# Layer normalisations of a fused network: the variance from two accumulating products in place of an addition and one product

### What does this kernel compute?

```python
def _layernorm(x, axis=-1, eps=1e-05):
    m = jnp.mean(x, axis=axis, keepdims=True)
    v = jnp.var(x, axis=axis, keepdims=True)
    return (x - m) / jnp.sqrt(v + eps)
...
            ms = jnp.mean(jnp.square(x), axis=-1, keepdims=True)
            return x * jax.lax.rsqrt(ms + EPS) * g
...
    h = h + _L0_attn_ref(_layernorm(h, axis=-1), ...)
    h = h + _L0_ffn_ref(_layernorm(h, axis=-1), ...)
    h = h + _L1_attn_ref(_layernorm(h, axis=-1), ...)
```

### What does the change do?

The variance of a tile of tokens is formed by two products that accumulate in one column of the accumulation memory, one for each squared half. They wait for the squaring itself. GpSimd's addition, its semaphore and GpSimd's part in the norms are gone; the squares are no longer overwritten.

```diff
-        self.sq_summed = sc.sem(tag + "_sq_summed")
...
         def variance(i):
-            pe.wait_ge(self.sq_summed, i + 1)
+            pe.wait_ge(self.squared, i + 1)
             if i >= 2:
                 pe.wait_ge(self.std_ready, i - 1)
             for t in range(self.tiles):
                 at = i * self.w + t * self.tile
-                mm = nc.tensor.matmul(self.ps[0:self.tile, 6 + i % 2, t:t + 1], self.sq[:, 0, at:at + self.tile],
-                                      self.avg[:, 0:1], start=True, stop=True)
+                for k in range(KD):
+                    mm = nc.tensor.matmul(self.ps[0:self.tile, 6 + i % 2, t:t + 1], self.sq[:, k, at:at + self.tile],
+                                          self.avg[:, 0:1], start=(k == 0), stop=(k == KD - 1))
             mm.then_inc(self.var_ready, 1)
...
-    def gpsimd(self, nc, pool):
-
-        with nc.gpsimd.Fori(0, self.n) as i:
-            pool.wait_ge(self.squared, i + 1)
-            nc.gpsimd.tensor_tensor(self.at(self.sq, 0, i), self.at(self.sq, 0, i), self.at(self.sq, 1, i),
-                                    ALU.add).then_inc(self.sq_summed, 1)
...
-            ln.gpsimd(nc, pool)
...
-        @block.gpsimd
-        def _(pool):
-            ln.gpsimd(nc, pool)
```

### What did one profiled run look like?

How to read it: one execution, slowest core, us unless ns; L and a number is a source line. 1 busy time by engine, 2 the same in 40 slices (tenths; PEclk the granted TensorE clock), 3 DMA queues, 4 the chain that set the end, 5 groups by cost and what they waited for, 6 DMA issues and landing times. The chain is left out here.

```text
span 3306.7 us, 35956 instructions
## 1 busy us (share of the span) xinstructions
PE 2555.8 (77%) x12068; PEld 1671.6 (51%) x12068; DVE 1335.4 (40%) x2188; ACT 872.0 (26%) x1652; POOL 501.8 (15%) x531
## 2 busy tenths in 40 slices
PE   4999796677665553879878946778779787679996
PEld 3444344455553432645456535556556544456664
DVE  4777204456443434422233233454442433332222
ACT  1555211332122220451123312222223211212221
POOL 3110003233220000100003531000000000012222
PEclk6999897788876776889979966878778798679998
DMA  3000001000011101000021220000000000421113
GB/s 67 1 1 1 26 0 24 1 1 1 1 55 39 32 19 47 0 19 19 0 100 28 80 82 29 1 0 0 0 10 21 0 0 0 162 105 34 34 31 95
DMA packets 52630, 96.57 MB, mean 29 GB/s; under 512 B 18691, under 2 KB 35835, under 8 KB 50854
## 3 DMA queue, kind: packets, MB, share of 16 engines
q1 hardware_dynamic: 33960, 58.63, 5.5%
q0 software_dynamic: 15296, 27.34, 3.2%
q10 hardware_dynamic: 3256, 9.00, 0.9%
HBM read 72.14 MB, written 22.80 MB: 29 GB/s over the span
## 5 line engine op out<-in xcount | busy, mean ns | idle before, releaser
L593 PE MATMUL m_ps<-m_w,m_xt 128*128 (+1 forms) x744 | 293.0, 534 | 0.4 <-issue 0.4
L942 DVE TENSOR_TENSOR m_hid<-m_act_g,m_ps 128x229 f32<-128x229 f32 (+1 forms) x168 | 64.5, 384 | 380.8 <-ACT m_act_g L762 380.8
L627 PE MATMUL m_ps<-m_w,m_ht 114*128 (+2 forms) x744 | 182.4, 386 | 10.3 <-ACT m_y L783 10.0
L593 PEld LDWEIGHTS m_ps<-m_w,m_xt 128*128 128x128 f32 (+1 forms) x744 | 134.1, 191 | 101.1 <-issue 85.4
L2588 DVE TENSOR_REDUCE ta_mx<-ta_ps_s 128x2 f32<-128x1024 f32 x128 | 150.7, 1219 | 48.6 <-PE ta_ps_s L2431 48.6
L627 PEld LDWEIGHTS m_ps<-m_w,m_ht 114*128 114x128 f32 (+2 forms) x744 | 133.8, 191 | 31.5 <-issue 16.3
L2546 ACT ACTIVATE ta_pt<-ta_ps_s 128x1024 f32<-128x1024 f32 x128 | 124.6, 1023 | 67.4 <-PE ta_ps_s L2447 66.6
L699 POOL DMA_INDIRECT s_y<-m_y,m_slot x84 | 82.5, 982 | 324.1 <-ACT m_y L783 308.1
L762 ACT ACTIVATE m_act_g<-m_ps 128x229 f32<-128x229 f32 (+2 forms) x186 | 65.6, 353 | 174.4 <-PE m_ps L593 174.1
L2116 ACT ACTIVATE q_pt<-q_ps_s 128x768 f32<-128x768 f32 (+2 forms) x96 | 55.2, 579 | 195.3 <-PE q_ps_s L2037 174.2
L2167 DVE TENSOR_REDUCE q_mx<-q_ps_s 128x2 f32<-128x256 f32 (+2 forms) x96 | 73.0, 787 | 76.8 <-PE q_ps_s L2037 66.6
(11 more groups left out here) (719 smaller groups left out, 5580.3 us busy)
## 6 DMA issues: line engine op xcount, KB each, us to landing
m_w<-in_m_w SPq DMA_DIRECT2D x8, 2144.0 KB, 8.5
m_w<-in_m_w SPq DMA_DIRECT2D x1, 5120.0 KB, 16.1
f0e_w<-in_f_w SPq DMA_DIRECT2D x27, 128.0 KB, 2.1
f0e_gate<-s_gate SPq DMA_DIRECT2D x9, 256.0 KB, 3.3
tx_w<-in_L_txt_w SPq DMA_DIRECT2D x2, 1024.0 KB, 6.2
s_extra<-f0r_zero SPq DMA_DIRECT2D x1, 2016.0 KB
s_rows<-f0r_rows SPq DMA_DIRECT2D x2, 1008.0 KB
f0x_rows<-s_extra SPq DMA_DIRECT2D x1, 2016.0 KB
```

What stands on the lines that cost most here:

```text
L593: mm = nc.tensor.matmul(ps[0:n, u_bank(q, c), 0:2 * (f1 - f0)], xt[q % 2][:, k, 0:n], both[:, :, k, f0:f1], start=(k == 0), stop=(k == KD ...
L627: mm = nc.tensor.matmul(ps[0:n, Y_BANK, 0:D], ht[q % 2][0:FT[f], f, 0:n], of[0:FT[f], f * D:(f + 1) * D], start=(f == 0), stop=(f == NF - 1))
L942: v.tensor_tensor(hid[q % 2][:, f0:f1], act_g[q % len(act_g)][:, f0:f1], ps[:, u_bank(q, c), f1 - f0:2 * (f1 - f0)], ALU.mult).then_inc(hi ...
```

### How fast was the old version?

| what | value |
|---|---|
| measured, median of 3 runs | 3316.26 us (3316.01 to 3327.09) |
| profiled execution: its own time | 3308.72 us |
| profiled execution: span of the core | 3306.7 us |
| TensorE products busy | 2555.8 us (77%) |
| TensorE weight loads busy | 1671.6 us (51%), overlapping the products |
| VectorE busy | 1335.4 us (40%) |
| ScalarE busy | 872.0 us (26%) |
| GpSimd busy | 501.8 us (15%) |
| mean granted TensorE clock | 0.834 of full speed |

### What did the forecast say?

TensorE was taken to bound the second half of each norm; 47 us for nine norms plus 3.3 us each less a little for two made about 50 us, giving 3364 us, with 3338 to 3380 us 8 times in 10.

### Did it help?

Run time went up by 1.8%.

The changed kernel is slower: 3383.4 us (median of 4 runs, 3370.19 to 3396.78) against 3321.68 us for the kernel before in the same comparison. The ratio is 1.0179, with a 95% interval of 1.0120 to 1.0238, or about 59 us (40 to 79); the two medians are 61.7 us apart. A second comparison with other runs of both gave the same ratio, 1.0179 (1.0136 to 1.0223).

What follows compares the result with a forecast made beforehand.

Steps and rivals of the forecast that it cites:

- TensorE bounds the second half of a norm: In norm s1n, a later chunk's variance and an earlier one's spreading follow without a break on TensorE, 2.52 us a round.
- The addition lay beside the path: GpSimd's 0.96 us addition a chunk gates no round: ScalarE squares all chunks before its first square root, so removal gains nothing.
- Lower clock level in most rounds: Six added pairs a chunk in the rounds cost 0.70 us at the upper level, 1.25 us at the lower, mostly the lower.
- The rival in which an unbroken TensorE keeps the upper level: Rounds of 18 pairs take 2.1 against 2.52 us, kernel near 3298 us; faster by over 0.5% was given 0.03.
- 47 us for the nine norms with six chunks: 5.2 us each: 2.8 to 5.0 us from four chunks' rounds, 0.2 to 1.3 us overrun from the first two.
- The two text norms: Norms with four chunks: two rounds of eight added pairs at the lower level, 3.3 us each less a little.
- The sum: All eleven norms' added time, 47 us for nine plus 3.3 us each less a little for two: about 50 us, 1.5%.
- The starting point: The time of the kernel before on which the predicted 3364 us stood: a median of 3316.26 us from three runs.

### Why the kernel got slower, and where the prediction was right and wrong

The cause is TensorE's 388 added pairs of a weight load and a one-column product, on the path that sets the norms' time. With the second product alone, and GpSimd's addition kept, the kernel took 1.0149 times the kernel before (1.0117 to 1.0182); with the addition and its wait taken out and still one product for each tile (of half the features) it took 0.9989 times (0.9970 to 1.0008). The eleven norms took 260.9 and 263.8 us in two profiles of the kernel before and 316.2 and 319.3 us in two of the changed kernel, 55 us more on average, where the whole kernel got slower by about 59 us (40 to 79). What is left over is not assigned to a cause: the rest of the span varied by 24 us between two profiles of the kernel before.

- **TensorE bounds the second half of a norm: right.** In the norm before the gated scan, a round of one variance and one spreading took 2.52 us before and 3.76 us after. The 1.24 us between them are the six added pairs (weight load and product) of a chunk, whose price was read as 1.25 us at the lower clock level. That the two lengths of six pairs, 0.70 and 1.25 us, belong to the two clock levels was read from a mean clock; the stretches of the rounds in which they lie show it, in the kernel before (us, busy time and records of PE, PEld, DVE, ACT and POOL, granted clock, DMA share, GB/s):

```profile
1326.43:1327.74 1.31, 1.31 (x14) 1.31 (x13) 0.19 (x1) 0.27 (x1) 0.26 (x1) 1.00 0.00 0
1329.46:1331.98 2.52, 2.52 (x14) 2.52 (x13) 1.04 (x3) 0.26 (x1) 0.00 (x0) 0.50 0.00 0
```

  A moving operand of one column didn't make these products cheap: six pairs took 0.70 us at the upper level and 1.25 us at the lower, 117 and 208 ns for a pair, and the six pairs of the spreading, with 122 moving columns, took the other 1.27 us of the round at the lower level. That the weight load is what sets this price is argued from that, and no run separates the two. The Trainium skill, page "TensorE: Matmul & The Clock Gate", section on LDWEIGHTS, says that a load's time goes by the columns of the weights and not by the contraction, columns over 1.2 GHz. That would be an estimate of 102 ns for 122 columns, near what the trace shows for a pair at the upper level and half of what it shows at the lower, where the measurement decides; no run here varied the contraction.

- **The addition lay beside the path: right.** ScalarE squares all chunks before its first square root, and no round can start before that. Without the addition TensorE was idle for the same 1.19 us ahead of the third variance of the norm before the gated scan. The trace of the kernel before named GpSimd as the releaser of that wait, but when its addition was taken away the wait stayed and went to ScalarE.

- **Lower clock level in most rounds: right.** In the norm before the query attention the stretch from the first spreading on ran at a granted clock of 0.50 before (13.1 us) and 0.54 and 0.50 after (16.7 and 16.8 us). The rival in which an unbroken TensorE keeps the upper level, and the kernel ends faster, did not happen: in the changed norm before the gated scan the upper level lasted through the 36 pairs without a break, then it fell in the first round (granted clock 0.62) and the next two ran at 0.50.

- **47 us for the nine norms with six chunks: right in size, in part by luck.** They took 214 us before and 260 us after on average of two profiles, 46 us more or 5.1 us each, where 5.2 us were forecast. By parts, 4.2 us came after the first spreading, where the variances of three chunks lie, and 0.9 us ahead of it. The forecast's own prices are at most 3.75 us for the first part (3 x 1.25) and 0.9 to 2.5 us for the second, so one came out over its price and the other at its lower end. The part that it left out is rounds that ran at the upper level before and fell to the lower one: in the norm before the gated scan the first round took 1.31 us at a granted clock of 1.00 before and 3.06 us at 0.62 after, 1.75 us more where six pairs at the lower level are 1.24 us. In the norm without a mean, which ran at 0.50 throughout in both kernels, the part after the first spreading grew from 13.0 to 16.7 us, just 3 x 1.24 us.

- **The two text norms: mis-sized, a step that failed.** They were priced at two rounds of eight added pairs, 3.3 us each less a little. They cost 9.7 us together, 4.9 us each. The 16 pairs added for the first two chunks were put at nothing, with no row for it. The timeline of the first text norm before (line 168 variance, 180 spreading):

```profile
377.64 1.05 PE L168 MATMUL tn_ps<-g_avg,tn_ln_sq 128*128 128x1 f32 x8 [3.36 <-POOL tn_ln_sq L188]
378.88 1.16 PE L168 MATMUL tn_ps<-g_avg,tn_ln_sq 128*128 128x1 f32 x8 [0.18 <-POOL tn_ln_sq L188]
...
381.20 1.84 PE L168 MATMUL tn_ps<-g_avg,tn_ln_sq 128*128 128x1 f32 x8 [1.16 <-ACT tn_ln_rstd L200]
382.83 1.83 PEld L180 LDWEIGHTS tn_ps<-g_ident,tn_ln_rstd 128*128 128x128 f32 x8
```

  and after:

```profile
378.69 10.14 PE L168 MATMUL tn_ps<-g_avg,tn_ln_sq 128*128 128x1 f32 x48 [1.85 <-ACT tn_ln_sq L189]
...
388.62 1.83 PEld L180 LDWEIGHTS tn_ps<-g_ident,tn_ln_rstd 128*128 128x128 f32 x8
```

  and in a second profile of the changed kernel:

```profile
375.27 3.73 PE L168 MATMUL tn_ps<-g_avg,tn_ln_sq 128*128 128x1 f32 x32 [1.58 <-ACT tn_ln_sq L189]
...
380.33 3.54 PE L168 MATMUL tn_ps<-g_avg,tn_ln_sq 128*128 128x1 f32 x16 [1.33 <-ACT tn_ln_rstd L193]
...
383.67 1.83 PEld L180 LDWEIGHTS tn_ps<-g_ident,tn_ln_rstd 128*128 128x128 f32 x8
```

  From the first variance product to the first spreading it took 5.2 us with gaps before (377.64 to 382.83), 9.9 us without a gap after (378.69 to 388.62), and 8.4 us with a gap in the second profile after (375.27 to 383.67). Not all of this is the number of pairs: the granted clock of the three stretches was 0.70, 0.52 and 0.73. The products start 1.5 us earlier after the first squaring, but that gains nothing by itself, as the third variance waits for ScalarE's first square root, with the addition (1.16 us in the timeline above) as with the addition taken out and one product left (1.49 us). Whether the first two chunks' pairs fit into the time up to that square root went by the clock: at 1.00 all 32 of them took 3.73 us and TensorE still waited 1.33 us, so there they did cost nothing; at 0.52 they ran past it. In the second text norm all 48 pairs ran without a gap in both profiles of the changed kernel. So in three of the four profiled text norms after the change, pairs that were put at nothing cost time; how much of the 3 us too little is theirs, and how much the lower clock's, is not separated.

- **The sum: added up too low, the other step that failed.** Nine norms at 5.2 us and two at 3.3 us make 53.4 us. The prediction took "a little" off the second term, called the sum about 50 us and carried 48 us (3364 less 3316.26) into its time, with no row for the 5.7 us between. The norms measured 55.4 us: its terms were short by 2.0 us, and the 47.7 us that it carried by 7.7.

- **The starting point: taken as fixed, and too low.** The predicted 3364 us stood on a median of 3316.26 us from three runs. With a fourth run the median beside the changed kernel was 3321.68 us, and thirteen later runs of the same kernel had 3323.78 us, from 3306 to 3330 us. The measured ratio, 1.0179, on 3316.26 us would be 3376 us, inside the stated 3338 to 3380 us; the measured 3383 us are outside. The range had no room for a starting point that itself moves by 5 to 8 us. It moves in part because stages outside the norms do: the query attention alone took 463 and 483 us in two profiles of one and the same kernel. The 19.4 us by which the forecast was too low are then 5.4 us of the starting point, 5.7 us of the sum, 2.0 us of the norms (the text norms 3.1 us more than priced, the nine others 1.1 us less), and 6.3 us by which the medians lie further apart than the norms explain; the cause of these stays open.

### What carries over to other kernels?

Before work is moved from an idle engine to another, ask which of the two is busy without a break in that stage: here an addition of 0.96 us on GpSimd was free, and its replacement, six more pairs of a weight load and a product on TensorE, cost 1.24 us a round at the lower clock level. Price a small product with weights of its own by rows of such pairs, at the clock level of that very stage, and count every chunk that carries it, the first ones too, against the idle time that it can really fill: the same 32 pairs fitted at one clock level and not at the other. Add the terms up again before the last line is written. A wait that the trace puts down to an engine is worth nothing if another condition opens at the same moment, and a range for the time needs the spread of the starting point added to that of the change.

### What did the runs show of the hardware?

TensorE's records can fill a stretch while its clock is at the lower level: in the second half of the norm before the query attention the products were busy for 12.03 of 13.10 us at a granted clock of 0.50 in the kernel before, and for 15.80 of 16.80 us at 0.50 in the second profile of the changed one:

```profile
1987.60:2000.70 13.10, 12.03 (x55) 11.49 (x55) 5.85 (x10) 1.05 (x4) 0.00 (x0) 0.50 0.00 0
```

```profile
2031.80:2048.60 16.80, 15.80 (x73) 15.27 (x73) 5.85 (x10) 1.05 (x4) 0.00 (x0) 0.50 0.00 1
```

The granted clock of a stage with the same program varied from execution to execution: 0.80 and 0.75 in the query attention of the kernel before, with 463.2 and 483.4 us, while VectorE's busy time stayed at 211.3 and 211.6 us. The Trainium skill, page "TensorE: Matmul & The Clock Gate", part 1 on the clock gate, says of the start of a kernel that the number of products at the lower level varies between runs; in this stage, in the midst of one, these two numbers show such a variation.
